# Ternary down weights made in the attention loop, gate and up pieces rounded between silus

## The diff under test

In the attention loop a tile now has eight pieces of 128x1024 in the four slab buffers. The down matrix is summed first, eight sums a tile. After its scale is known (tile 5), 32 pieces of the loop read the down matrix a second time, and are rounded by ScalarE and clipped by VectorE into WD, which lies where the tiles of XN (normalized x) stood that the loop has already used. The FFN stage has gate and up alone, in pieces of 128x1024 with eight buffers, and the roundings and clips of the next block stand between the silus and gated products of this one. The scales' sums over partitions go through one matmul with ones in place of two. The FFN's buffers move, and WG and WU are laid out by block.

```diff
-    WD = AT("WD", [128, 32, D], FP8, F0 + 65536)
-    slab = AT("slab", [128, 4, 2048], F32, F0 + 155648)
+    WD = AT("WD", [128, 32, D], FP8, XN0)
+    F1 = XN0 + 34816
+    WG = AT("WG", [128, 8, 8, 512], FP8, F1)
+    slab = AT("slab", [128, 8, 1024], F32, F1 + 114688)
...
+    SPLIT = [(8, 0)] * 6 + [(4, 4)] * 7 + [(8, 0), (4, 4), (8, 0)]
+    ABS0 = [sum(a for a, c in SPLIT[:t]) for t in range(NT + 1)]
+    CNV0 = [sum(c for a, c in SPLIT[:t]) for t in range(NT + 1)]
+    def half_slab(m, sl):
+        src = (wd_l, wg_l, wu_l)[m]
+        return src[sl // 2, :, 1024 * (sl % 2):1024 * (sl % 2) + 1024]
...
@@ def sp_attn(e)
+            for p in range(8 * t, 8 * t + 8):
+                if p >= 4:
+                    u, k = divmod(p - 4, 8)
+                    if k < SPLIT[u][0]:
+                        e.wait_ge(abs_done, ABS0[u] + k + 1)
+                    else:
+                        e.wait_ge(wd_clip, CNV0[u] + k - SPLIT[u][0] + 1)
...
+                e.dma_start(out=slabA[:, p % 4, :], in_=half_slab(m, sl)
+                            ).then_inc(ab_in[p % 4], 16)
@@ def dve_attn(e)
+        def wd_clips(t, k0, k1):
+            for k in range(k0, min(k1, SPLIT[t][1])):
+                c = CNV0[t] + k
+                p = 8 * t + SPLIT[t][0] + k
+                e.wait_ge(rq_mm, c // 2 + 1)
+                e.wait_ge(wd_round, c + 1)
+                e.tensor_scalar(out=WD[:, c, :],
+                                in0=slab_ints(slabA[:, p % 4, :]),
+                                scalar1=1.0, scalar2=-1.0, op0=Alu.min,
+                                op1=Alu.max, saturate=False
+                                ).then_inc(wd_clip, 1)
...
             if prev:
+                wd_clips(t - 1, 2, 4)
...
                 pt_copy(t, 2)
+                wd_clips(t, 0, 1)
...
                 r_copy(1, t)
+                wd_clips(t, 1, 2)
@@ def act_attn(e)
+        def piece(t, k):
+            p = 8 * t + k
+            buf = slabA[:, p % 4, :]
+            e.wait_ge(ab_in[p % 4], 16 * (p // 4 + 1))
+            if k < SPLIT[t][0]:
+                idx = ABS0[t] + k
+                e.activation(out=buf, in_=buf, func=AFT.Abs,
+                             accum_out=absS[:, idx:idx + 1]
+                             ).then_inc(abs_done, 1)
+            else:
+                e.wait_ge(wd_scale, 1)
+                e.activation(out=slab_ints(buf), in_=buf, func=AFT.Copy,
+                             scale=wsc[:, 0:1]).then_inc(wd_round, 1)
...
-                slab_sum(6 * t)
+                piece(t, 0)
+                piece(t, 1)
                 values_copy(t, 0)
...
                 exps(t, 2)
                 exps(t, 3)
-                slab_sum(6 * t + 1)
-                slab_sum(6 * t + 2)
-                slab_sum(6 * t + 3)
+                piece(t, 2)
+                piece(t, 3)
+                piece(t, 4)
                 values_copy(t, 2)
-                slab_sum(6 * t + 4)
+                piece(t, 5)
                 values_copy(t, 3)
-                slab_sum(6 * t + 5)
+                piece(t, 6)
+                piece(t, 7)
@@ def sp_ffn(e)
+        for idx in range(64):
+            nt, q = divmod(idx, 8)
+            if idx >= 8:
+                e.wait_ge(slab_clip, idx - 7)
+            e.dma_start(out=slab[:, idx % 8, :],
+                        in_=half_slab(1 + q // 4, 4 * nt + q % 4)
+                        ).then_inc(slab_in[idx % 8], 16)
@@ def act_ffn(e), and dve_ffn(e) alike with clip_slab and gated
-        for idx in range(4):
+        for idx in range(8):
             round_slab(idx)
         for nt in range(8):
-            for idx in range(4 * nt + 4, 4 * nt + 8):
-                round_slab(idx)
             for t in range(GRP):
+                if nt < 7:
+                    for q in range(8 * t // 3, 8 * (t + 1) // 3):
+                        round_slab(8 * nt + 8 + q)
                 silu(t, nt)
-        for idx in range(36, 48):
-            round_slab(idx)
-            if idx % 4 == 3:
-                round_h((idx - 36) // 4)
+        for t in range(GRP):
+            round_h(t)
@@ def pe_ffn(e)
         for nt in range(8):
-            e.wait_ge(slab_clip, 4 * nt + 4)
+            e.wait_ge(slab_clip, 8 * nt + 8)
             for t in range(GRP):
                 gate_up(t, nt)
-        e.wait_ge(slab_clip, 48)
         for t in range(GRP, NT):
```

More of the change, by code:

```diff
@@ L101, in build_nc @@
     stt = NEXT("stt", [128, 4], F32)
-    wrow = NEXT("wrow", [128, 4], F32)
-    onesf = NEXT("onesf", [128, 130], F32)
+    onesf = NEXT("onesf", [128, 128], F32)
     am = NEXT("am", [128, 1], F32)
@@ L123, in build_nc @@
     rbg = NEXT("rbg", [128, NH], F32)
+    XN0 = cursor[0]
     XN = NEXT("XN", [128, 17, 8, 128], BF16)
@@ L188, in build_nc @@
     poolz = AT("poolz", [128, 196], BF16, CX0 + 8192 + 512)
-    WG = AT("WG", [128, 8, INNER], FP8, F0)
-    WU = AT("WU", [128, 8, INNER], FP8, F0 + 32768)
-    WD = AT("WD", [128, 32, D], FP8, F0 + 65536)
-    H = AT("H", [128, 3, INNER], F32, F0 + 98304)
-    XQ = AT("XQ", [128, 4, 8, 128], BF16, F0 + 147456)
-    slab = AT("slab", [128, 4, 2048], F32, F0 + 155648)
[L197 to L201, removed]
+    WD = AT("WD", [128, 32, D], FP8, XN0)
+    XQ = AT("XQ", [128, 4, 8, 128], BF16, F0)
+    assert F0 + 8192 <= XN0
+    F1 = XN0 + 34816
+    WG = AT("WG", [128, 8, 8, 512], FP8, F1)
+    WU = AT("WU", [128, 8, 8, 512], FP8, F1 + 32768)
+    H = AT("H", [128, 3, INNER], F32, F1 + 65536)
+    slab = AT("slab", [128, 8, 1024], F32, F1 + 114688)
+    xh = AT("xh", [128, 2, 32, 128], BF16, F1 + 114688)
+    atl = AT("atl", [128, 2, D], F32, F1 + 131072)
+    yb = AT("yb", [128, 2, D], F32, F1 + 139264)
+    sg_sb = AT("sg_sb", [128, 2, 512], F32, F1 + 147456)
+    outb = AT("outb", [128, D], F32, F1 + 151552)
     psum = nc.alloc_psum_tensor("psum", [128, 4096], F32).ap()
@@ L300, in dve_ln @@
         n = 0
-        e.memset(onesf[:, 0:1], 1.0)
-        e.memset(onesf[0:1, 1:130], 1.0)
+        e.memset(onesf[:, :], 1.0)
         e.memset(wsc[:, :], 0.0).then_inc(ones_ready, 1)
@@ L531, in build_nc @@
     abs_tot = sem("abs_tot")
-    abs_row = sem("abs_row")
+    wd_scale = sem("wd_scale")
+    wd_round = sem("wd_round")
+    wd_clip = sem("wd_clip")
     xr_in = sem2("xr_in")
@@ L581, in s_view, with slab_ints @@
             "p (b h j) -> p h b j", b=2, h=4)
+    SPLIT = [(8, 0)] * 6 + [(4, 4)] * 7 + [(8, 0), (4, 4), (8, 0)]
+    ABS0 = [sum(a for a, c in SPLIT[:t]) for t in range(NT + 1)]
+    CNV0 = [sum(c for a, c in SPLIT[:t]) for t in range(NT + 1)]
+    assert ABS0[NT] == 96 and CNV0[NT] == 32
+    def half_slab(m, sl):
+        src = (wd_l, wg_l, wu_l)[m]
+        return src[sl // 2, :, 1024 * (sl % 2):1024 * (sl % 2) + 1024]
+    def slab_ints(buf):
+        return buf.bitcast(I16).rearrange(
+            "p (n two) -> p n two", two=2)[:, :, 0]
     def sp_attn(e):
@@ L589, in sp_attn @@
                         ).then_inc(xr_in[t % 2], 16)
[L590 to L598, removed]
+            for p in range(8 * t, 8 * t + 8):
[5 more added lines that the diff above has]
+                        e.wait_ge(wd_clip, CNV0[u] + k - SPLIT[u][0] + 1)
+                k = p - 8 * t
+                if k < SPLIT[t][0]:
+                    m, sl = divmod(ABS0[t] + k, 32)
+                else:
+                    m, sl = 0, CNV0[t] + k - SPLIT[t][0]
+                e.dma_start(out=slabA[:, p % 4, :], in_=half_slab(m, sl)
+                            ).then_inc(ab_in[p % 4], 16)
     def pe_attn(e):
@@ L858, in pe_attn @@
                     vgate_chunk(pb[7], t + 2)
+                if t == 5:
+                    e.wait_ge(abs_sum, 1)
+                    e.matmul(pb[7][:, 288:289], onesf[:, :], stt[:, 0:1],
+                             start=True, stop=True)
                 for pair in range(2):
@@ L863, in pe_attn @@
                 inst.then_inc(rq_mm, 1)
[L865 to L869, removed]
+        e.wait_ge(abs_sum, 2)
+        e.matmul(pb[4][:, 0:2], onesf[:, :], stt[:, 1:3],
                  start=True, stop=True).then_inc(abs_tot, 1)
@@ L909, in rq_copy @@
                                        op=Alu.add)
+            if n == 7:
+                e.tensor_scalar(out=wsc[:, 3:4], in0=bank[:, 288:289],
+                                scalar1=1.0 / (D * INNER), scalar2=1e-5,
+                                op0=Alu.mult, op1=Alu.max)
             if g:
@@ L919, in rq_copy @@
             last.then_inc(rq_evac, 1)
+            if n == 7:
+                e.wait_ge(rq_evac, n + 1)
+                e.reciprocal(out=wsc[:, 0:1],
+                             in_=wsc[:, 3:4]).then_inc(wd_scale, 1)
         def row_max(t, g):
@@ L1009, in dve_attn @@
             prev = t >= 1
+            if t == 5:
+                e.wait_ge(abs_done, 32)
+                e.reduce_sum(stt[:, 0:1], absS[:, 0:32],
+                             axis=AX.X).then_inc(abs_sum, 1)
             if prev:
@@ L1129, in dve_attn @@
```

(61 more changed lines are left out.)

## What the kernel has to compute

```python
def _weight_quant(w):
    scale = 1.0 / jnp.clip(jnp.mean(jnp.abs(w)), 1e-05)
    wq = jnp.clip(jnp.round(w * scale), -1.0, 1.0) / scale
    return w + jax.lax.stop_gradient(wq - w)
def _bitlinear(x, w):
    return jnp.einsum('bsi,oi->bso', _act_quant(x), _weight_quant(w))
gate = jax.nn.silu(_bitlinear(x, w_gate))
up = _bitlinear(x, w_up)
return _bitlinear(gate * up, w_down)
...
xn = _layernorm(x, axis=-1)
x = x + _L0_attn_ref(xn, ...) + _L0_ffn_ref(xn, w_gate, w_up, w_down)
```

## Where the time went without the edit

| What | Value |
|---|---|
| median of 3 runs | 1453.6 us (1453.13 to 1455.05) |
| the profiled execution's own time | 1452.93 us |
| its span on the slowest core | 1451.4 us |
| PE (TensorE) busy | 1171.5 us, 81% |
| DVE (VectorE) busy | 731.3 us, 50% |
| ACT (ScalarE) busy | 609.8 us, 42% |
| PE in the chain that ended last | 70% |
| DMA in that chain | 7% |
| ACT rounding of slabs (L1300) in that chain | 5% |
| read from HBM | 162.03 MB |

### Its profile

One profiled execution on the slowest core, in us unless ns is written; L12 is line 12 of the kernel. 1 busy time (PEld: TensorE's weight loads), 2 busy tenths in 40 slices (PEclk: granted clock), 3 DMA queues, 4 the chain that ended last, 5 costly groups with the idle time before them and its releaser, 6 DMA issues.

```text
span 1451.4 us, 24543 instructions; the slowest of 8 cores (1442.3 to 1451.4 us)
## 1 busy us (share of the span) xinstructions
PE 1171.5 (81%) x9088; PEld 653.7 (45%) x9088; DVE 731.3 (50%) x1284; ACT 609.8 (42%) x913; POOL 119.0 (8%) x134
## 2 busy tenths in 40 slices
PE   0424689999999998436663499999999999999987
PEld 0212366767676765212221244444444444444443
DVE  4467567778787877334445433433333433333421
ACT  1657436666566665366668712222212222212300
POOL 1284000000000000000000000000000000000010
PEclk9755699999999999768887699999999999999998
DMA  9996506364545555296665501111101111100010
GB/s 203 210 231 185 172 16 204 132 210 141 197 154 174 178 160 191 96 338 232 229 227 222 176 1 37 37 37 37 37 1 37 37 37 37 37 1 30 30 58 30
DMA packets 47813, 174.11 MB, mean 120 GB/s; under 512 B 5584, under 2 KB 7888, under 8 KB 41552
## 3 DMA queue, kind: packets, MB, share of 16 engines
q1 hardware_dynamic: 36576, 145.27, 30.2%
q0 software_dynamic: 11120, 27.27, 7.8%
HBM read 162.03 MB, written 20.97 MB: 126 GB/s over the span
## 4 chain that ended last, share of the span: by engine, by line
PE 70%; DMA 7%; ACT 7%; issue 7%; DVE 7%; SPq 1%; DVEq 0%; ACTq 0%; POOLq 0%; POOL 0%; PEldq 0%; PEld 0%
PE psum L1456 14%; PE psum L1458 14%; PE psum L1469 8%; PE psum L1471 8%; PE psum L605 7%; ACT slab L1300 5%; DMA xb<-x_own 4%; PE psum L613 4%; PE psum L817 4%; PE psum L660 2%; PE psum L1443 2%; DMA slab<-wu_l 2%; PE psum L649 1%; PE psum L670 1%; PE psum L628 1%
## 5 line engine op out<-in xcount | busy, mean ns | idle before, releaser
L1456 PE MATMUL psum<-WG,XQ 128*128 128x512 fp8e4 x1024 | 399.3, 390 | 73.4 <-DVE H L1372 44.0
L1458 PE MATMUL psum<-WU,XQ 128*128 128x512 fp8e4 x1024 | 398.3, 389 | 0.0
L1309 ACT ACTIVATE sg_sb<-psum,gsc 128x512 f32<-128x512 f32 x128 | 86.9, 685 | 479.4 <-PE psum L1456 479.3
L1469 PE MATMUL psum<-WD,xh 128*128 128x512 fp8e4 x512 | 197.1, 385 | 6.4 <-DVE yb L1402 6.4
L1471 PE MATMUL psum<-WD,xh 128*128 128x512 fp8e4 x512 | 197.1, 385 | 0.0
L1372 DVE SCALAR_TENSOR_TENSOR H<-psum,usc,sg_sb 128x512 f32<-128x512 f32 x128 | 95.9, 749 | 193.3 <-ACT sg_sb L1309 193.3
L1456 PEld LDWEIGHTS psum<-WG,XQ 128*128 128x128 bf16 x1024 | 102.4, 100 | 201.3 <-issue 90.2
L1458 PEld LDWEIGHTS psum<-WU,XQ 128*128 128x128 bf16 x1024 | 102.2, 100 | 123.2 <-issue 11.3
L1361 DVE TENSOR_SCALAR xh<-psum 128x1024 bf16<-128x1024 f16 x64 | 41.3, 687 | 218.4 <-PE psum L1443 218.4
L605 PE MATMUL psum<-XN,Wqkv 128*128 128x128 bf16 x2112 | 132.5, 222 | 22.1 <-DVE lsf L1051 20.3
L605 PEld LDWEIGHTS psum<-XN,Wqkv 128*128 128x128 bf16 x2112 | 123.9, 100 | 25.5 <-issue 25.3
(11 more groups left out here) (160 smaller groups left out, 1313.5 us busy)
## 6 DMA issues: line engine op xcount, KB each, us to landing
slabA<-wg_l SPq DMA_DIRECT2D x32, 512.0 KB, 6.7
slabA<-wu_l SPq DMA_DIRECT2D x32, 512.0 KB, 7.2
slabA<-wd_l SPq DMA_DIRECT2D x32, 512.0 KB, 7.1
slab<-wg_l SPq DMA_DIRECT2D x16, 1024.0 KB, 6.9
slab<-wu_l SPq DMA_DIRECT2D x16, 1024.0 KB, 7.2
slab<-wd_l SPq DMA_DIRECT2D x16, 1024.0 KB, 7.2
xb<-x_own SPq DMA_DIRECT2D x16, 512.0 KB, 23.9
xb<-x_other SPq DMA_DIRECT2D x16, 512.0 KB, 7.1
```

Source lines behind the costliest of these rows:

```text
L1456: gi = e.matmul(bg[:, :], XQ[:, t % 4, kk, :], WG[:, kk, sl], start=(kk == 0), stop=(kk == 7))
L1458: ui = e.matmul(bu[:, :], XQ[:, t % 4, kk, :], WU[:, kk, sl], start=(kk == 0), stop=(kk == 7))
L1469: e.matmul(pd[:, 0:512], xh[:, k % 2, kc, :], WD[:, kc, 0:512], start=(kc == 0), stop=(kc == 31))
```

## Forecast, written ahead of the run

TensorE was taken to set the pace in the token loop, the weights (ScalarE roundings, VectorE clips) at the FFN's start. Wait removed, blocks shortened, smaller last piece, work added: 1453.6 - 34 - 33 - 2 + 8 = 1393 us, range 1377 to 1412.

## Timing with the edit

Change in run time: -2.6%.

The changed kernel takes 1414.72 us (median of 4 runs, 1412.71 to 1419.87) against 1453.68 us before: a ratio of 0.9736, with a 95% interval of 0.9708 to 0.9764. The change gains 39 us; 61 were forecast, and the time lies 2.7 us above the range. In some executions the cores of one die run longer at a lower granted clock; every ratio here leaves such executions out, while a time is the median of all, which moves the kernels with such an execution by at most 1.5 us.

What follows compares the result with a forecast made beforehand.

Steps and rivals of the forecast that it cites:

- The smaller last piece: Start of the FFN: the smaller last piece of weights was to give about 2 us more.
- the price of the added work: Token loop: 32 more pieces on ScalarE and 32 clips on VectorE, charged 0.3 us a tile and 3 at the last: 8 us.
- Both have that room under PE: Token loop: ScalarE can take some 40 us and VectorE some 20 us of added work while TensorE sets the pace.
- stand where VectorE waits for PE: Token loop: the added clips, some 20 us, were said to fall where VectorE waits for TensorE.
- the remaining 5.5 us: Before the transposes of H: a silu, H's scales and first rounding are left of the 39.5 us wait, about 5.5 us.
- the first gain: Between gate/up blocks and transposes of H: TensorE's 39.5 us wait for the last down slab's clip goes, 34 us gained.
- The reading of the wait: Gate and up blocks: about 18.3 us each, since a block's third silu stands behind four roundings.
- about 14 us a block: Gate and up blocks, interleaved: ScalarE's 8 x 1.3 + 3 x 0.68 us and a few gaps.
- if its clock stays up: Gate and up blocks: condition under which TensorE needs only 10.4 us of a block's about 14 us.
- a close second limit: Gate and up blocks: DMA needs some 13 us for a block's 4.2 MB, close behind ScalarE's about 14 us.

## Review

### Why the prediction was wrong on the size

The main cause of the gain was named rightly, and it has two parts. First, TensorE no longer waits for the down weights between the gate and up blocks and the transposes of H, the gated product: 40.1 us became 5.2 us, where 5.5 us had been forecast. With the down weights moved and the roundings put back in block order, those 5.2 us stayed while the blocks went back to 141.6 us and the kernel to 1441.4 us. Second, the roundings between the silus shorten the eight blocks, from 146.7 to 115.3 us, where 113 us had been forecast. Together that is 66 us of gain against 67 forecast. The smaller last piece, forecast at 2 us, was worth 1.3.

The step that failed is the price of the added work: "Both have that room under PE", with clips that "stand where VectorE waits for PE", 0.3 us a tile and 3 us at the last tile, 8 us in all. It was 18 us: 12.3 in the loop and 5.8 at its last tile. The room was read from busy shares over 100 us (VectorE at 78%), but the free time was not where the clips were put. Two of a tile's four clips open the next tile, between the copy of k and the gating of the attention output, in a stretch where VectorE works almost without a break (6.89 of 7.17 us) until the normalized latent weights that TensorE transposes. Their 1.3 us delayed TensorE by nearly as much: with these two clips left out, the tiles that have all four fell from 26.33 to 25.13 us, against 24.67 us for a tile without conversions, the loop by 7.7 us, and the kernel to 1407.65 us. That the rest of the 12.3 us belongs to the two single clips is likely, but no run shows it. ScalarE's extra sums cost nothing within the loop: tiles with eight sums kept the 24.67 us. At the last tile the eight sums were forecast at 3 us and that stretch grew by 5.8; without the two clips it was still 50.1 us, 4.1 over before. The chain waited 7.89 us there for a load in place of 3.60, which is as much; no run with fewer sums in that tile was made.

A second term was missing from the sum. The roundings of H of three tiles used to be hidden among those of the down weights. The forecast counted the first tile's four as part of the remaining 5.5 us, and not the other eight, 9 us of ScalarE, which hold back the next tile's silus. The rest of the kernel grew by 5.9 us through it; with these eight put behind later silus, it fell back to 630.3 us, that of before, and the kernel to 1410.39 us.

These two, 10 and 6 us over the forecast, are three quarters of the 22 us that the forecast was off. Of the rest, 1.6 us are the blocks (31.4 us gained of 33), 0.7 the smaller piece and 1.0 the time ahead of the loop, less 0.9 that the first gain was larger than forecast. The slowest core lay 7.2 us above the median core in the profiled execution (1412.0 against 1404.8) and 4.6 above it before (1451.4 against 1446.8); as this was 3.8 to 7.4 us in the four executions of the changed kernel, no cause is claimed for that part.

The blocks came out nearly right in sum, in part by luck. The reading of the wait was off in one word: it is a block's first silu, not its third, that stood behind the four roundings, and TensorE waited for the gated product behind it (44.0 us in eight blocks). The time of ScalarE, "about 14 us a block", was right where the clock held: such blocks took 13.7 us. But the condition "if its clock stays up" was not priced in the sum, and it was met in a part of the blocks only. TensorE waited the same 3.2 us at most borders between blocks. Where all 48 products behind a border ran at full speed, the block took 13.7 us; where 7, 8 or 14 of them ran at half speed, 15.2, 15.4 and 16.6 us. The mean came to 15.0 us where 14.5 had been forecast, and the eight blocks took 110.1 to 120.0 us by core. DMA, called a close second limit at 13 us a block, did not hold them: its share swung between 0.68 and 0.99 while the loads lasted, and on the slowest core ScalarE waited for none between 655 and 768 us.

What holds a block beyond ScalarE's work is what stands behind its second silu, and the clock that this costs. With the kernel before interleaved, its four large slabs one, one and two ahead of the three silus, two roundings of 2.55 us and a clip of 1.23 us stood there; TensorE waited 3.8 us at each border, its granted clock averaged 0.82 between its two levels of 1.2 and 2.4 GHz, and the kernel took 1442.32 us. With two, one and one, the wait was 1.6 us, the clock 0.96, a block 12.8 us, and the kernel took 1410.12 us. The changed kernel lies between them: 3.4 us a border on average, a clock of 0.90. Of the 384 gate and up products of the eight blocks, some 94 ran at half speed with one, one and two, 39 in the changed kernel and 20 with two, one and one, against some 88 in the kernel before (medians of the cores). At half speed the next product starts 0.427 us later in place of 0.216, so, as an estimate, the clock makes some 10 of the 31 us that the blocks gained, and about half of the 31 us between the two orders of large slabs. The Trainium skill's page "TensorE: Matmul & The Clock Gate", section "A second HAM failure mode: psum-queue depth-cycling", tells of a kernel that cycles through PSUM banks, whose short idle times between groups of matmuls let the clock swing between half and full, and of throughput lost by it. The trace agrees on the swing and its price, 0.82 against 0.96 with the same matmuls, but the idle times here come from a wait for clips.

So the move of the down weights, the larger part of the change, earned 35 us and gave back about 24 (12.3 in the loop, 5.8 at its last tile, 5.9 behind the blocks); by itself it was worth about 12 us. The order of four roundings and their clips could earn more than the whole change. Both together, with two large slabs ahead of the first silu, were not tried.

### What to carry to other kernels

A share of busy time tells how much an engine does, not when: before work is put onto an engine with 22% to spare, look at the timeline for the stretch in which it goes in, and ask whether the engine that sets the pace waits for it there. When a wait is removed, list what ran in its shadow, for that now needs a place of its own. When one engine alternates between preparing the next block and finishing this one, count what stands between its last two finishing steps, since that, and the clock that TensorE loses while it waits, sets the block's length.

### What the hardware showed beyond that

- Halving a rounding did not halve its time: 128x2048 took 2.55 us and 128x1024 took 1.42 us, so by these two, as an estimate, about 0.29 us of each (2 x 1.42 - 2.55) does not depend on the size, and eight small pieces cost about 1 us a block more than four large ones.
- The granted clock fell behind short waits, but not behind each of them: behind border waits of 3.2 us in the changed kernel, none, 7, 8 or 14 of a block's 48 products ran at half speed. What decides between these is not shown. On average waits of 3.4 to 3.8 us a border went with clocks of 0.81 to 0.90, waits of 1.6 us with 0.96, and in the token loop, between 400 and 500 us with waits of 1.7 us at most, the clock was 1.00.
- A DMA share near 1 did not mean that anyone waited for loads: between 712 and 736 us of the changed kernel it was 0.96 to 0.99, at 300 GB/s, and ScalarE waited for none.
- With all eight cores reading weights, one core's loads held 328 GB/s for 94 us at a DMA share of 0.97.
